# Attention with relative positions on one core: near-first layout of the natural score tiles, one transpose for two corner blocks, and two groups of probability products

**Profile.** The page is one execution under the profiler, slowest core; times in us unless marked ns, Lnnn a source line. Parts: engine busy times, 40 slices in busy tenths (PEclk is TensorE's granted clock), DMA queues, the critical chain, the costliest instruction groups (busy, mean ns, idle before and its releaser), DMA issues. The chain is left out here.

```text
span 815.8 us, 17464 instructions
## 1 busy us (share of the span) xinstructions
PE 736.8 (90%) x5542; PEld 502.3 (62%) x5605; DVE 640.8 (79%) x1742; ACT 491.2 (60%) x906; POOL 401.4 (49%) x677
## 2 busy tenths in 40 slices
PE   5346799999999999999999999999975889999995
PEld 3244566666666666566666666665534758989884
DVE  4735899899989998999999998999925485565565
ACT  5521367766776677667766677666673664355563
POOL 9266556775677567665776567755201720000004
PEclk9759899999999999999999999999998699999999
DMA  6668788777877787768876887777006000000001
GB/s 183 180 180 254 218 234 246 210 215 224 243 223 217 210 250 224 217 193 242 243 214 198 234 247 213 210 224 239 21 1 157 9 1 1 1 2 1 1 1 52
DMA packets 166345, 131.26 MB, mean 161 GB/s; under 512 B 12896, under 2 KB 155872, under 8 KB 166256
## 3 DMA queue, kind: packets, MB, share of 16 engines
q1 hardware_dynamic: 165424, 129.68, 54.4%
q0 software_dynamic: 256, 0.33, 0.2%
q10 hardware_dynamic: 576, 0.13, 0.1%
HBM read 89.02 MB, written 40.83 MB: 159 GB/s over the span
## 5 line engine op out<-in xcount | busy, mean ns | idle before, releaser
L796 ACT ACTIVATE probs<-tps 128x512 f32<-128x512 f32 x512 | 278.4, 595 | 138.5 <-PE tps L704 83.2
L885 DVE TENSOR_REDUCE st<-nat 128x1 f32<-128x768 f32 (+5 forms) x384 | 225.6, 614 | 0.0
L630 POOL TENSOR_SCALAR fix<-cmask,raw 128x128 f32<-128x128 f32 x248 | 93.7, 397 | 173.1 <-ACT raw L822 173.1
L880 DVE CUSTOM_DVE_ANT_0 near<-nat,skew 128x384 f32<-128x384 f32 (+1 forms) x256 | 131.6, 514 | 44.8 <-PE nat L675 44.7
L668 PE MATMUL nat<-kst,qst 126*128 126x512 bf16 (+4 forms) x768 | 154.8, 310 | 13.2 <-DMA skew<-skew_ring 8.0
L634 POOL TENSOR_TENSOR raw<-raw,fix 128x1024 f32<-128x1024 f32 x62 | 146.6, 2365 | 5.2
L740 PE MATMUL pv<-probs,vst 128*32 128x512 f32 x1024 | 136.4, 605 | 4.9 <-ACT probs L796 0.8
L704 PE MATMUL tps<-ident,near 128*128 128x128 f32 x704 | 128.3, 274 | 0.0
L697 PE MATMUL tps<-qst,kst 128*128 128x512 bf16 (+3 forms) x449 | 121.0, 296 | 3.9 <-ACT probs L796 1.3
L897 DVE TENSOR_SCALAR near<-near,m_hat 128x384 f32<-128x384 f32 (+1 forms) x256 | 122.5, 520 | 0.0
L675 PE MATMUL nat<-ident,skew 128*128 128x128 f32 x704 | 120.8, 275 | 0.0
(11 more groups left out here) (182 smaller groups left out, 862.7 us busy)
## 6 DMA issues: line engine op xcount, KB each, us to landing
skew<-skew_ring SPq DMA_DIRECT2D x64, 1024.0 KB, 7.2
skew_ring<-raw SPq DMA_DIRECT2D x64, 512.0 KB, 4.0
kst<-kparts SPq DMA_DIRECT2D x32, 96.0 KB
skew_ring<-zeros SPq DMA_DIRECT2D x1, 2048.0 KB
kst<-kparts SPq DMA_DIRECT2D x32, 64.0 KB
qparts<-probs SPq DMA_DIRECT2D x6, 256.0 KB, 3.0
kparts<-probs SPq DMA_DIRECT2D x6, 256.0 KB, 4.2
rawq<-qparts SPq DMA_DIRECT2D x32, 48.0 KB
```

Of the source, the lines that this page charges most:

```text
L630: last = nc.gpsimd.tensor_scalar(fix[:, t, :], mask[:], r[:, kind, t, col:col + 1], 0.0, ALU.mult, ALU.add)
L796: nc.scalar.activation(probs[:, n, :], tps[n % 2][:], ACT.Exp, scale=SCALE).then_inc(exp_done, 1)
L880: nc.vector.tensor_tensor_reduce(out=near[u % 2][:, t, x0:x1], in0=nat[t % 2][:, lo:hi], in1=skew[u % 2][:, 0, t, x0:x1], scale=1.0, scala ...
L885: nc.vector.reduce_max(st[:, t, piece:piece + 1], nat[t % 2][:, c0:c1], AX_X)\
```

**Old kernel.**

| what | value |
|---|---|
| time, median of 3 (lowest, highest) | 821.33 us (819.6, 823.45) |
| profiled execution: time, span | 817.53 us, 815.8 us |
| PE busy, whole span | 736.8 us, 90% |
| DVE busy, whole span | 640.8 us, 79% |
| ACT busy, whole span | 491.2 us, 60% |
| `nat` matmuls L668, mean | 768, 310 ns |
| `nat` transposes L675, mean | 704, 275 ns |
| `pv` products L740 (records), mean | 1,024, 605 ns |
| far maxima L885, mean | 384, 614 ns |
| tile 3 of two successive units starts at | 400.32 us, 416.76 us |

**Reference program.**

```python
rel_pos = jnp.clip(rel + 64, 0, 127)            # rel = key index - query index
p2c_pos = jnp.clip(-rel + 64, 0, 127)
scores = jnp.einsum('bhqd,bhkd->bhqk', Q, K) * scale
c2p = take_along_axis(einsum('bhqd,shd->bhqs', Q, pos_key) * scale, rel_pos)
p2c = swapaxes(take_along_axis(einsum('bhkd,shd->bhks', K, pos_query) * scale, p2c_pos))
probs = jax.nn.softmax(scores + c2p + p2c, axis=-1)
ctx = jnp.einsum('bhqk,bhkd->bhqd', probs, V)
# then: output projection, residual, layernorm, mixture of 8 experts (top 2), residual, layernorm
```

**Patch.** The natural tile's columns are laid out with the near keys first (up to 384 columns) and the far keys behind. Its bf16 product is then cut by `natural_pieces` at the side change, at the bank boundary and where the source columns jump: 3, 3, 4, 5, 5, 5, 4, 4 pieces for tiles 0 to 7, where it was 3 for each. The far maximum is one reduction per tile (there were two for tiles 2 to 5). The position blocks of one kind are loaded to `pskew`, even and odd tiles apart, so that the two half-filled corner blocks of a tile are neighbours: one transpose through a permutation `swap` writes both, and a tile has 2 transposes instead of 3 (tiles 0 and 7 had 2 and keep 2). The load becomes two DMAs of half the size. The products `pv` come in two runs of eight, at steps 1 and 5.

```diff
+        def natural_pieces(t):
+            lo, hi = near_cols(t)
+            edge = t * P + HALF
+            pieces = []
+            for at, c0, c1, side in ((0, lo, edge, 0), (edge - lo, edge, hi, 1), (hi - lo, 0, lo, 0), (hi, hi, T, 1)):
+                while c1 > c0:
+                    n = min(c1 - c0, QH - at % QH)
+                    if pieces and at % QH and pieces[-1][2:] == (c0, side):
+                        pieces[-1] = pieces[-1][0:2] + (c0 + n, side)
+                    else:
+                        pieces.append((at, c0, c0 + n, side))
+                    at, c0 = at + n, c0 + n
+            return pieces
...
-        PV_AT = {7: (1, 0), 1: (2, 1), 3: (2, 2), 5: (2, 3)}
+        PV_AT = {1: (2, (0, 1)), 5: (2, (2, 3))}
...
+                        for odd in range(2):
+                            src = bass.AP(scr["ring"], ring + (NT + odd) * P * 2 * S,
+                                          [[2 * S - 1, P], [2 * P * 2 * S, NT // 2], [1, 2 * S]])
+                            sp.dma_start(pskew[i][:, odd, HALF:HALF + NT // 2 * 2 * S], src).then_inc(skew_in[i], 16)
...
-                for side, c0, c1 in ((0, 0, edge), (1, edge, T)):
-                    for b0 in (0, QH):
-                        l, r = max(c0, b0), min(c1, b0 + QH)
-                        if r > l:
-                            nc.tensor.matmul(o[:, l:r], q[0:M_ROW, t * P:(t + 1) * P], k[0:M_ROW, side, l:r],
-                                             start=b0 not in started, stop=False, skip_group_check=True)
-                            started.add(b0)
-                for kt, x0 in ((t - 1, 2 * P), (t, P), (t + 1, 0)):
-                    if 0 <= kt < NT:
-                        c = kt * P
-                        last = nc.tensor.matmul(o[:, c:c + P], pk[:, kt, x0:x0 + P], ident[:],
-                                                start=False, stop=True, is_transpose=True, skip_group_check=True)
+                for at, c0, c1, side in natural_pieces(t):
+                    nc.tensor.matmul(o[:, at:at + c1 - c0], q[0:M_ROW, t * P:(t + 1) * P], k[0:M_ROW, side, c0:c1],
+                                     start=at // QH not in started, stop=False, skip_group_check=True)
+                    started.add(at // QH)
+                c, x = t * P - lo, HALF + t // 2 * 2 * S + HALF
+                nc.tensor.matmul(o[:, c:c + P], pk[:, t % 2, x:x + P], ident[:],
+                                 start=False, stop=True, is_transpose=True, skip_group_check=True)
+                x = (t + 1) // 2 * 2 * S
+                ends = pk[:, (t + 1) % 2, x:x + 2 * HALF]
+                if 0 < t < NT - 1:
+                    both = o[:, HALF:HALF + 2 * 3 * HALF].rearrange("p (a c) -> p a c", a=2)[:, :, 0:HALF]
+                    last = nc.tensor.matmul(both, ends, swap[:],
+                                            start=False, stop=True, is_transpose=True, skip_group_check=True)
...
-                        for piece, c0, c1 in far_pieces(t):
-                            nc.vector.reduce_max(st[:, t, piece:piece + 1], nat[t % 2][:, c0:c1], AX_X)\
-                                .then_inc(far_done, 1)
+                        nc.vector.reduce_max(st[:, t, 1:2], nat[t % 2][:, hi - lo:T], AX_X).then_inc(far_done, 1)
```

More of the change, by code:

```diff
@@ L212, in _ @@
                 pool.wait_ge(masks, 10 + half)
+            nc.gpsimd.memset(keep["swap"][:], 0.0).then_inc(masks, 1)
+            pool.wait_ge(masks, 12)
+            nc.gpsimd.affine_select(out=keep["swap"][:], in_=keep["swap"][:], compare_op=ALU.not_equal, fill=1.0,
+                                    base=HALF, pattern=[[-1, P]], channel_multiplier=1).then_inc(masks, 1)
+            pool.wait_ge(masks, 13)
+            nc.gpsimd.affine_select(out=keep["swap"][:], in_=keep["swap"][:], compare_op=ALU.not_equal, fill=1.0,
+                                    base=-HALF, pattern=[[-1, P]], channel_multiplier=1).then_inc(masks, 1)
             nc.gpsimd.memset(zrow, 0.0).then_inc(rows_set, 1)
@@ L438, in sem @@
             return ctx.enter_context(nc.semaphore(name))
-        ident, identb = keep["ident"], keep["identb"]
+        ident, identb, swap = keep["ident"], keep["identb"], keep["swap"]
         tab = keep["tab"]
@@ L446, in attention @@
         fix = sb("fix", [P, NT, S])
-        skew = [sb(f"skew{i}", [P, 2, NT, NEAR]) for i in range(2)]
+        skew = [sb(f"skew{i}", [P, NT, NEAR]) for i in range(2)]
+        pskew = [sb(f"pskew{i}", [P, 2, HALF + NT // 2 * 2 * S + HALF]) for i in range(2)]
         near = [sb(f"near{i}", [P, NT, NEAR]) for i in range(2)]
         probs = keep["probs"]
-        st = sb("st", [P, NT, 3])
+        st = sb("st", [P, NT, 2])
         mx = sb("mx", [P, NT])
@@ L485, in near_cols @@
             return max(0, (t - 1) * P), min(T, (t + 2) * P)
-        def far_pieces(t):
+        def natural_pieces(t):
             lo, hi = near_cols(t)
-            return [(i + 1, c0, c1) for i, (c0, c1) in enumerate(((0, lo), (hi, T))) if c1 > c0]
-        FAR = [sum(len(far_pieces(t)) for t in range(n)) for n in range(NT + 1)]
+            edge = t * P + HALF
[9 more added lines that the diff above has]
+            return pieces
         def slots():
@@ L561, in _ @@
                     if u >= 2:
-                        sp.wait_ge(skew_in[i], 32 * (u // 2))
+                        sp.wait_ge(skew_in[i], 48 * (u // 2))
                     for kind in range(2):
@@ L578, in _ @@
                         sp.wait_ge(skew_out[kind], 16 * (u + 1))
-                        src = bass.AP(scr["ring"], ring + kind * NT * P * 2 * S,
-                                      [[2 * S - 1, P], [P * 2 * S, NT], [1, 2 * S]])
-                        sp.dma_start(skew[i][:, kind, :, HALF:HALF + 2 * S], src).then_inc(skew_in[i], 16)
+                        if kind == 0:
+                            src = bass.AP(scr["ring"], ring, [[2 * S - 1, P], [P * 2 * S, NT], [1, 2 * S]])
+                            sp.dma_start(skew[i][:, :, HALF:HALF + 2 * S], src).then_inc(skew_in[i], 16)
+                            continue
+                        for odd in range(2):
+                            src = bass.AP(scr["ring"], ring + (NT + odd) * P * 2 * S,
+                                          [[2 * S - 1, P], [2 * P * 2 * S, NT // 2], [1, 2 * S]])
+                            sp.dma_start(pskew[i][:, odd, HALF:HALF + NT // 2 * 2 * S], src).then_inc(skew_in[i], 16)
         @block.gpsimd
@@ L587, in _ @@
                 for c in (0, NEAR - HALF):
-                    nc.gpsimd.memset(skew[i][:, :, :, c:c + HALF].rearrange("p a t c -> p (a t) c"), 0.0)\
-                        .then_inc(zeroed, 1)
+                    nc.gpsimd.memset(skew[i][:, :, c:c + HALF], 0.0).then_inc(zeroed, 1)
+                for c in (0, HALF + NT // 2 * 2 * S):
+                    nc.gpsimd.memset(pskew[i][:, :, c:c + HALF], 0.0).then_inc(zeroed, 1)
             for i in range(2):
@@ L640, in natural @@
                 if n == 0:
-                    pe.wait_ge(zeroed, 4)
+                    pe.wait_ge(zeroed, 8)
                     pe.wait_ge(keep["rows_in"], 16 * 3)
@@ L652, in natural @@
                                              start=True, stop=True)
-                    pe.wait_ge(skew_in[u % 2], 32 * (u // 2 + 1))
+                    pe.wait_ge(skew_in[u % 2], 48 * (u // 2 + 1))
                 if n >= 2:
                     pe.wait_ge(near_done, n - 1)
-                    pe.wait_ge(far_done, FAR[NT] * ((n - 2) // NT) + FAR[(n - 2) % NT + 1])
+                    pe.wait_ge(far_done, n - 1)
                 o, q, k = nat[t % 2], qst[u % 4], kst[u % 4]
-                pk = skew[u % 2][:, 1]
@@ L661, in natural @@
-                edge = min(t * P + HALF, T)
+                pk = pskew[u % 2]
+                lo, hi = near_cols(t)
                 started = set()
-                for side, c0, c1 in ((0, 0, edge), (1, edge, T)):
-                    for b0 in (0, QH):
-                        l, r = max(c0, b0), min(c1, b0 + QH)
-                        if r > l:
-                            nc.tensor.matmul(o[:, l:r], q[0:M_ROW, t * P:(t + 1) * P], k[0:M_ROW, side, l:r],
-                                             start=b0 not in started, stop=False, skip_group_check=True)
-                            started.add(b0)
@@ new lines, in natural @@
+                c, x = t * P - lo, HALF + t // 2 * 2 * S + HALF
[7 more added lines that the diff above has]
+                                            start=False, stop=True, is_transpose=True, skip_group_check=True)
+                else:
+                    c = P if t == 0 else 0
+                    last = nc.tensor.matmul(o[:, c:c + P], ends, ident[:],
+                                            start=False, stop=True, is_transpose=True, skip_group_check=True)
@@ L729, in _ @@
                     if t in PV_AT:
-                        lag, g = PV_AT[t]
+                        lag, groups = PV_AT[t]
                         u = s - lag
```

(30 more changed lines are left out.)

**Forecast.** TensorE paces, but only down to VectorE's need: 15.2 us work plus 0.8 idle, with jitter 16.05 us per unit. Saving 0.45 us times 32, 14.4 us, from 821.3 gives 807 us, range 795 to 817.

**Outcome.** Change in run time: +1.1%.

The changed kernel takes 829.13 us (median of 4, 828.45 to 830.35), against 820.47 us before: a ratio of 1.0114, 95% interval 1.0074 to 1.0154. The profiled execution has a span of 827.5 us, against 815.8.

What follows compares the result with a forecast made beforehand.

Steps and rivals of the forecast that it cites:

- TensorE's saving: Attention stage: fewer transposes and merged product runs cut TensorE's need by about 1.25 us, to 15.25 us per unit.
- VectorE's busy time: Attention stage: four fewer reductions per unit save VectorE 0.25 us, so its work falls to about 15.2 us.
- the idle time of VectorE: Behind the products of step 5: VectorE, already waiting 0.73 us, will idle about 0.8 us per unit.
- the 0.45 us that the prediction called a gain: Attention stage: each unit falls from about 16.5 to 16.05 us, which over 32 units gives 14.4 us.
- The prediction's way to a slower kernel: Two 2 us product bursts starve VectorE, then ScalarE's exp: 16.8 us per unit, 830 us; chance of slower 0.07.

**Why the prediction was wrong.**

The main cause is the pairing of the products. With the layout and the shared transpose alone the kernel took 812.4 us (ratio 0.9925); with the products in two runs of eight alone it took 854.3 us (1.0446); with both, 829.1 us (1.0114). The pairing delays the chain of short VectorE instructions that makes the row maxima until, in every second unit, it falls into GpSimd's subtraction, and it lengthens VectorE's wait behind the products. TensorE was busy for 16.26 us of a unit before and 15.56 after, so it did save 0.70 us; but its idle time grew from 0.24 to 1.15 us, and 0.71 of that is the wait for the row maxima (17.0 us in 24 units). The effects do not simply add up: multiplied, the two single ratios would give 1.037.

TensorE's saving was foreseen in kind and nearly in size. The prediction said that TensorE would need 15.25 us per unit, 1.25 less than the 16.5 of a unit. With seven eighths of GpSimd's second subtraction left out TensorE is full again, busy 98.6% of a 15.51 us unit, 15.29 us; before it was 98.6% of 16.50, 16.26 us. As far as busy time tells it, that is 0.97 us saved. What pieces, transposes and merged runs cost TensorE itself is not to blame.

VectorE's busy time was foreseen too: 15.2 us, measured 15.13. But the prediction took it for work. Part of it is holding: GpSimd's subtraction over 1,024 columns (2.36 us, operands in SBUF) holds a VectorE instruction that also works on SBUF. With that subtraction cut to one block VectorE is busy 13.87 us in the same changed kernel.

The step that failed is the idle time of VectorE. The prediction let VectorE wait only behind the products of step 5, for about 0.8 us, and added that to its work: 15.2 + 0.8 = 16.0 us. Measured, VectorE is not busy for 1.58 us of a unit: 1.25 us on average behind the products, and 0.33 elsewhere. The first was 0.86 us before, in two lengths of which the prediction had read the shorter, 0.73, and it grew by 0.39 where the prediction had it grow by less than 0.1. The second was there before, 0.31 us, and the sum had no term for it. By the same sum the unit before would be 15.36 + 0.73 = 16.09 us, where it was 16.50: these 0.41 us are nearly all of the 0.45 us that the prediction called a gain. So the mechanism was named and its size was half of what was measured. The miss of 0.66 us per unit (16.71 against 16.05) times 32 is 21 us, nearly the whole distance from 807 to 829.

What the prediction did not see at all is where the row-maximum chain would land. The merged run puts one more group of products, about 1 us, between the raw tiles that start GpSimd's work and the last natural tile that starts the chain. Before the change the chain began 0.59 to 0.86 us ahead of the subtraction. After it, in every second unit it begins 0.46 us into it: an instruction of 0.17 us lasts 1.91, and TensorE stands still for up to 1.5 us. Two chains start 16.40 and 17.06 us apart in turn, and even the shorter distance is no better than the 16.33 us of the layout alone. With the products alone paired a chain instruction is held in every unit, by 1.7 and 2.05 us in turn. Splitting the subtraction in eight removed this wait and brought the changed kernel to 820.6 us (ratio 1.0037), although the loads of the position terms then came late and the first tile of a unit waited up to 2.5 us for them. The same split in the kernel before brought nothing (1.0043).

The prediction's way to a slower kernel, two bursts of products that starve VectorE and then ScalarE (0.07 for the slower side as a whole), was half right. The longer wait of VectorE behind the run is there. In the kernel with seven eighths of the subtraction left out, 793.2 us, it is as long, 1.35 us, and TensorE is full all the same; so it decides only while VectorE is full with work and held time. ScalarE was not starved into the path: TensorE's matmuls waited for its tiles for 0.5 us in 400.

A last part lies outside the units. In the profiled executions the drain behind the last row maxima took 30.8 us, against 26.1, with TensorE at half clock for 5 us of it. The prediction had no term for it.

Not settled: why the hold alternates between units, which the starts show and no run took apart, and how much the held chain and the longer wait behind the products each cost in the changed kernel. They are tied: TensorE's account puts most of the new idle time to the maxima, VectorE's puts nearly all of its own to the products. The kernel with seven blocks of the subtraction left out took away the hold and also made the position terms earlier. The kernel with the subtraction in eight pieces and a lighter load kept the hold in pieces, with the loads in time, and ran at 0.9967. VectorE's busy time is 0.93 us longer in the second than in the first and the unit 0.89 us, which speaks for the hold as the larger part of that difference, but it measures neither in the changed kernel.

**What to carry to other kernels.**

When the pacing engine has 98% and the next 93%, work out the second engine's whole unit, busy time and all its waits, before crediting the first with a gain; the wait that is seen at one place is not all of them. Look also at what its busy time is made of: an instruction that lasts 2 or 10 times as long as its likes is probably held, and if it ends together with an instruction of another engine, that time belongs to the other. What a hold costs depends on who waits for the held instruction: at the shifts it cost the kernel before nothing, at the row maxima it stopped TensorE. Joining two short interruptions of a double-buffered pipeline into one long one saves the gap ahead of one of them, but moves everything behind it against the other engines by its length, so place the short serial chain and the long foreign instruction on the timeline first.

**What the runs showed of the hardware.**

A VectorE instruction over 8 columns of SBUF waited for a GpSimd subtraction that had begun: 1.91, 1.87 and 2.22 us instead of 0.17, each ending within 0.03 us of GpSimd's end. The Trainium skill, "SBUF — State Buffer", section "Who interferes with whom", says that a VectorE instruction with two SBUF inputs contends with a GpSimd instruction that reads SBUF, and that the port pair they share is locked for the whole length of one instruction. The trace agrees, with the ends above; each of these three instructions has two inputs in SBUF. The profile counts the held time as VectorE's busy time.

VectorE's instructions that read the natural tile in PSUM were not held: during the subtraction of the first kind (410.73 to 413.09 us) the one at 412.10 took 0.56 us and the reduction 0.82, their usual lengths. With GpSimd's work in pieces of 128 columns the hold was about 0.2 us for each instruction (0.38 us instead of 0.17), but the subtraction as a whole took 3.5 us instead of 2.36.

Four products on 32 columns each, two records apiece, take 1.00 us to the next start, and eight in a run 1.86 us; in both cases about 0.3 us pass between the point at which the full-width work ahead should be issued and their start. Merging two runs of four is therefore worth about 0.4 us of TensorE's time (2.6 us against 2.17), if TensorE is the limit.
